# The last graph layer: W1c folded into the lower half of W2a, the nodes' own part moved into the last edge pass

**Profiler page.** The page is one execution under the profiler, slowest core; times in us unless marked ns, Lnnn a source line. Parts: engine busy times, 40 slices in busy tenths (PEclk is TensorE's granted clock), DMA queues, the critical chain, the costliest instruction groups (busy, mean ns, idle before and its releaser), DMA issues. The chain is left out here.

```text
span 16121.7 us, 259900 instructions
## 1 busy us (share of the span) xinstructions
PE 8240.4 (51%) x75452; PEld 7447.2 (46%) x75452; DVE 6705.2 (42%) x24185; ACT 5671.5 (35%) x13374; POOL 11290.4 (70%) x11862
## 2 busy tenths in 40 slices
PE   6555551566554753444432443441444444788886
PEld 4545541555554643333322333331444443777775
DVE  5555553777775863333344333334222224111112
ACT  2555551777774531222211222220211111333331
POOL 4777767677775457777767777767777773777773
PEclk9777765877887975666665666665555555999996
DMA  4444441322223743444432444432322221444441
GB/s 154 161 161 161 161 137 56 98 93 93 90 92 137 257 135 103 147 146 145 145 106 86 146 145 145 145 125 58 85 84 84 84 82 53 142 145 145 145 146 51
DMA packets 887810, 1965.20 MB, mean 122 GB/s; under 512 B 384390, under 2 KB 463440, under 8 KB 846481
## 3 DMA queue, kind: packets, MB, share of 16 engines
q1 hardware_dynamic: 418593, 797.27, 14.4%
q0 software_dynamic: 361120, 582.27, 14.3%
q10 hardware_dynamic: 107776, 582.40, 9.4%
HBM read 1095.90 MB, written 894.54 MB: 123 GB/s over the span
## 5 line engine op out<-in xcount | busy, mean ns | idle before, releaser
L112 POOL DMA_INDIRECT eg_got<-gat_table,eg_rows x4992 | 4726.6, 947 | 1541.5 <-issue 1494.8
L112 POOL DMA_INDIRECT e_got<-table,e_rows x3328 | 3159.5, 949 | 1029.9 <-issue 1004.0
L1321 PE MATMUL eg_ps_sum<-eg_got,eg_equal 128*128 128x136 f32 (+1 forms) x9984 | 2076.7, 383 | 274.1 <-DVE eg_got L1409 252.4
L1328 ACT ACTIVATE eg_outs<-eg_ps_sum 128x544 f32<-128x544 f32 (+1 forms) x1248 | 676.1, 542 | 4282.9 <-PE eg_ps_sum L1321 4270.6
L1321 PEld LDWEIGHTS eg_ps_sum<-eg_got,eg_equal 128*128 128x128 f32 x9984 | 1971.5, 292 | 337.5 <-ACT eg_outs L1328 182.8
L117 POOL DMA_INDIRECT sorted_rows<-sort_rows,sort_dest x1664 | 1621.2, 974 | 533.3 <-issue 499.2
L1353 PE MATMUL eg_small<-ident,eg_score 128*128 128x128 f32 (+1 forms) x312 | 138.6, 444 | 3176.0 <-DVE eg_score L1392 3176.0
L1353 PEld LDWEIGHTS eg_small<-ident,eg_score 128*128 128x128 f32 (+1 forms) x312 | 47.1, 151 | 3203.4 <-DVE eg_score L1392 3203.4
L1390 DVE TENSOR_TENSOR eg_diff<-eg_small,eg_got 128x128 f32<-128x128 f32 (+1 forms) x312 | 79.1, 254 | 2736.3 <-DMA eg_got<-gat_table,eg_rows 2736.3
L1587 DVE TENSOR_SCALAR e_got<-e_ps_second 128x512 f32<-128x512 f32 x416 | 287.8, 692 | 1828.8 <-PE e_ps_second L1570 1807.4
L567 PE MATMUL e_ps_sum<-e_got,e_equal 128*128 128x64 f32 x3328 | 630.2, 353 | 677.9 <-DMA e_got<-table,e_rows 677.9
(11 more groups left out here) (524 smaller groups left out, 21304.8 us busy)
## 6 DMA issues: line engine op xcount, KB each, us to landing
gat_out<-eg_outs ACTq DMA_DIRECT2D x208, 1152.0 KB
eg_equal_b<-equal_d SPq DMA_DIRECT2D x312, 512.0 KB
out<-e_outs ACTq DMA_DIRECT2D x208, 512.0 KB
out<-e_outs ACTq DMA_DIRECT2D x104, 1024.0 KB
values<-e_zeros_b SPq DMA_DIRECT2D x104, 768.0 KB
values_q<-e_zeros_b SPq DMA_DIRECT2D x104, 768.0 KB
sort_value<-values_q SPq DMA_DIRECT2D x104, 768.0 KB
e_value<-values SPq DMA_DIRECT2D x104, 768.0 KB
```

The source lines that it names most:

```text
L112: return e.indirect_dma_start(out, None, table, bass.IndirectOffsetOnAxis(ap=index, axis=0), **kw)
L1321: last_i = e.matmul(ps_sum[q % 2][:, i, 0:FG], equal[q % 4][:, i, :], got[k][:, t, :], start=True, stop=True)
L1328: e.activation(outs[k % 2][:, tiles, 0:FG], ps_sum[q % 2][:, :, 0:FG], ACT.Copy).then_inc(copied.sem, 1)
```

**Old kernel.**

| | us |
|---|---|
| median of the runs | 16102.5 |
| the profiled execution's span | 16121.7 |
| TensorE busy | 8240.4 (51%) |
| VectorE busy | 6705.2 (42%) |
| ScalarE busy | 5671.5 (35%) |
| GpSimd busy | 11290.4 (70%) |

**Computes.**

```python
h = relu(concatenate([x[sender], edge_attr]) @ W1a + b1a)
h = relu(h @ W1b + b1b)
upd = h @ W1c + b1c
sums = segment_sum(upd, receiver)
cnt = segment_sum(ones, receiver)
out = sums / maximum(cnt, 1.0)
agg2 = concatenate([x, out, u[batch]])
h2 = relu(agg2 @ W2a + b2a)
return h2 @ W2b + b2b
```

**Modification.** Since the sum over edges and the division by the count are linear, W1c (128 by 64) and the 64 lower rows of W2a that meet it are multiplied once on the chip into `w_join` (128 by 128). Ahead of the edge pass's loop, a prelude on TensorE, ScalarE and VectorE computes for every node x @ W2a[0:64] together with the terms of b2a, u and b1c (two added columns of `feat`, of ones and of min(count, 1)), writes it into `feat`, and adds b2b to x. The last stage then has two linear layers in place of three: `lin_m` with `w_join`, whose result is scaled by 1 / count and added to `feat`, and `lin_e` with W2b, where ScalarE's copy of the transposed tile applies the ReLU; both have two buffers of each kind. The weights are loaded in `g3c`, on the SyncE queue ahead of the loads that were there; W1c is read transposed, 64 by 128 elements of 4 bytes.

```diff
+        w_own, w_right, w_left, w_c_t, w_join, bias_e = own_weights
+        own_quads = [slice(t, min(t + QT, NT)) for t in range(0, NT, QT)]
+        K2 = D + 2
...
+        def pe_own_turn(e, b):
+            ts = own_quads[b]
+            if b >= 2:
+                e.wait_ge(own_down, b - 1)
+            for t in range(ts.start, ts.stop):
+                last_i = e.transpose(ps_first[b % 2][0:K2, t - ts.start, :], self.feat[:, t, 0:K2], self.ident[:, :])
+            last_i.then_inc(own_up, 1)
+
+        def pe_own(e, b):
+            ts = own_quads[b]
+            e.wait_ge(own_down, b + 1)
+            if b >= 2:
+                e.wait_ge(own_read, b - 1)
+            for i in range(ts.stop - ts.start):
+                last_i = e.matmul(ps_second[b % 2][:, i, :], h_t[b % 4][0:K2, i, :], w_own[:, :], start=True, stop=True)
+            last_i.then_inc(own_made, 1)
+
+        def act_own(e, b):
+            n = own_quads[b].stop - own_quads[b].start
+            e.wait_ge(own_up, b + 1)
+            if b >= 4:
+                e.wait_ge(own_made, b - 3)
+            e.activation(h_t[b % 4][0:K2, 0:n, :], ps_first[b % 2][0:K2, 0:n, :], ACT.Copy).then_inc(own_down, 1)
+
+        def dve_own(e, b):
+            n = own_quads[b].stop - own_quads[b].start
+            e.wait_ge(own_made, b + 1)
+            e.tensor_copy(self.feat[:, own_quads[b], :], ps_second[b % 2][:, 0:n, :]).then_inc(own_read, 1)
...
+            e.matmul(ps_sum[0][0:K2, 0, :], w_left[:, :], w_right[:, :], start=True, stop=True).then_inc(folded, 1)
+            e.matmul(ps_sum[1][:, 0, :], w_c_t[:, :], w_right[0:D, :], start=True, stop=True).then_inc(folded, 1)
+            e.wait_ge(widened, 2)
+            pe_own_turn(e, 0)
+            e.wait_ge(folds_read, 2)
+            for b in range(len(own_quads)):
+                if b + 1 < len(own_quads):
+                    pe_own_turn(e, b + 1)
+                pe_own(e, b)
+            e.wait_ge(own_read, len(own_quads))
             behind(e, pe_attr, pe_first, pe_second, pe_sum)
...
+            e.memset(self.feat[:, :, D:D + 1], 1.0).then_inc(widened, 1)
+            e.tensor_scalar(self.feat[:, :, D + 1], self.count[:, 0, :], 1.0, None, ALU.min).then_inc(widened, 1)
+            e.wait_ge(folded, 2)
+            e.tensor_copy(w_own[D:K2, :], ps_sum[0][D:K2, 0, :]).then_inc(folds_read, 1)
+            e.tensor_copy(w_join[:, :], ps_sum[1][:, 0, :]).then_inc(folds_read, 1)
+            for b in range(len(own_quads)):
+                dve_own(e, b)
+            e.tensor_tensor(self.x[:, :, :], self.x[:, :, :], across(bias_e[:, :], NT), ALU.add).then_inc(x_biased, 1)
...
+            for b in range(len(own_quads)):
+                act_own(e, b)
+            e.wait_ge(own_made, len(own_quads))
             behind(e, act_attr, act_relu, act_equal, act_copy)
...
             e.dma_start(b[:, :], ins["L3_gnn_b1b"].rearrange("(a n) -> a n", a=1).to_broadcast([3, H])).then_inc(w3_in, 16)
-            e.wait_ge(w3_cleared, 1)
+            e.dma_start(w_own[0:D, :], ins["L3_gnn_W2a"][0:D, :]).then_inc(w2_in, 16)
+            e.dma_start(w_right[0:D + 1, :], ins["L3_gnn_W2a"][D:H + 1, :]).then_inc(w2_in, 16)
+            e.dma_start(w_right[D + 1:D + 2, :], ins["L3_gnn_b2a"].rearrange("(a n) -> a n", a=1)).then_inc(w2_in, 16)
+            e.dma_start(w_c_t[:, :], ins["L3_gnn_W1c"].rearrange("h o -> o h")).then_inc(w2_in, 16)
+            e.dma_start(w_e[:, :], ins["L3_gnn_W2b"]).then_inc(w2_in, 16)
+            e.dma_start(bias_e[:, :], broadcast_row(ins["L3_gnn_b2b"], D)).then_inc(w2_in, 16)
+            e.wait_ge(w3_cleared, 3)
+            e.dma_start(w_left[0:D, D + 1:D + 2], ins["L3_gnn_b1c"].rearrange("(n a) -> n a", a=1)).then_inc(w2_in, 16)
+            e.dma_start(w_left[D:D + 1, D:D + 1], ins["L3_gnn_u"][0:1].rearrange("(n a) -> n a", a=1)).then_inc(w2_in, 16)
             for i in range(QT):
                 e.dma_start(w_attr[i * DE:(i + 1) * DE, i, :], ins["L3_gnn_W1a"][D:D + DE, :]).then_inc(w3_in, 16)
             close.sync(e)
             for j, ts in enumerate(CHUNKS):
                 lin_a.done(e, j)
...
+            e.wait_ge(w2_in, 8 * 16)
...
+            e.memset(w_left[:, :], 0.0).then_inc(w3_cleared, 1)
+            e.wait_ge(w3_cleared, 2)
+            e.memset(w_left[D:D + 2, D:D + 1], 1.0).then_inc(w3_cleared, 1)
             close.collect.vector(e)
...
-        lin_c = ChunkLinear(self, ph, "lin_c", agg[:, :, :], w_c[:, :], D, 3, lambda e, j: collect.ready(e, CHUNKS[j]), bufs=(2, 1))
-        lin_d = ChunkLinear(self, ph, "lin_d", both[:, :, :], w_d[:, :], H, 2, lambda e, j: lin_c.done(e, j), bufs=(2, 1))
-        lin_e = ChunkLinear(self, ph, "lin_e", self.feat[:, :, :], w_e[:, :], D, 2, lambda e, j: lin_d.done(e, j), bufs=(1, 1))
+        counted, x_out = ph.sem("counted"), ph.sem("x_out")
+        lin_m = ChunkLinear(self, ph, "lin_m", agg[:, :, :], w_join[:, :], H, 1, lambda e, j: collect.ready(e, CHUNKS[j]))
+        lin_e = ChunkLinear(self, ph, "lin_e", self.feat[:, :, :], w_e[:, :], D, 1, lambda e, j: lin_m.done(e, j), keep_as=ACT.Relu)
...
-            e.dma_start(w_c[:, :], ins["L3_gnn_W1c"]).then_inc(weights_in, 16)
...
-            e.wait_ge(weights_in, 128)
-            e.wait_ge(copied, 1)
-            in_steps(lambda j: lin_c.tensor(e, j), lambda j: lin_d.tensor(e, j), lambda j: lin_e.tensor(e, j))
-
-        def average(e, i, ts, n, ps):
-            m, bn = both[:, ts, D:H], bias_n[i % 2][:, 0:n, :]
-            e.tensor_tensor(m, ps, over(share[:, ts], D), ALU.mult).then_inc(lin_c.out, 1)
-            e.tensor_tensor(bn, across(bias_c[:, :], n), over(some[:, ts], D), ALU.mult).then_inc(lin_c.out, 1)
-            e.wait_ge(lin_c.out, 3 * i + 2)
-            e.tensor_tensor(m, m, bn, ALU.add).then_inc(lin_c.out, 1)
+            in_steps(lambda j: lin_m.tensor(e, j), lambda j: lin_e.tensor(e, j))
 
         def hidden(e, i, ts, n, ps):
-            f = self.feat[:, ts, :]
-            e.tensor_tensor(f, ps, across(bias_d[:, :], n), ALU.add).then_inc(lin_d.out, 1)
-            e.wait_ge(lin_d.out, 2 * i + 1)
-            e.tensor_scalar(f, f, 0.0, None, ALU.max).then_inc(lin_d.out, 1)
+            for k, t in enumerate(range(ts.start, ts.stop)):
+                last_i = e.scalar_tensor_tensor(self.feat[:, t, :], ps[:, k, :], share[:, t:t + 1], self.feat[:, t, :], ALU.mult, ALU.add)
+            last_i.then_inc(lin_m.out, 1)
 
         def finish(e, i, ts, n, ps):
-            x = self.x[:, ts, :]
-            e.tensor_tensor(x, ps, x, ALU.add).then_inc(lin_e.out, 1)
-            e.wait_ge(lin_e.out, 2 * i + 1)
-            e.tensor_tensor(x, x, across(bias_e[:, :], n), ALU.add).then_inc(lin_e.out, 1)
+            e.tensor_tensor(self.x[:, ts, :], ps, self.x[:, ts, :], ALU.add).then_inc(lin_e.out, 1)
 
         def vector(e):
             collect.vector(e)
             e.tensor_scalar(share[:, :], self.count[:, 0, :], 1.0, None, ALU.max).then_inc(counted, 1)
-            e.tensor_scalar(some[:, :], self.count[:, 0, :], 1.0, None, ALU.min).then_inc(counted, 1)
-            e.tensor_copy(both[:, :, 0:D], self.feat[:, :, 0:D]).then_inc(copied, 1)
+            e.wait_ge(counted, 1)
+            e.reciprocal(share[:, :], share[:, :]).then_inc(counted, 1)
             e.wait_ge(counted, 2)
-            e.reciprocal(share[:, :], share[:, :]).then_inc(counted, 1)
-            e.wait_ge(counted, 3)
-            e.wait_ge(weights_in, 128)
-            e.scalar_tensor_tensor(bias_d[:, :], w_u[:, :], u[:, :], bias_d[:, :], ALU.mult, ALU.add).then_inc(biased, 1)
-            e.wait_ge(biased, 1)
-            e.wait_ge(copied, 1)
-            in_steps(lambda j: lin_c.vector(e, j, average), lambda j: lin_d.vector(e, j, hidden),
-                     lambda j: lin_e.vector(e, j, finish))
+            in_steps(lambda j: lin_m.vector(e, j, hidden), lambda j: lin_e.vector(e, j, finish))
 
         def scalar(e):
-            in_steps(lambda j: lin_c.scalar(e, j), lambda j: lin_d.scalar(e, j), lambda j: lin_e.scalar(e, j))
+            in_steps(lambda j: lin_m.scalar(e, j), lambda j: lin_e.scalar(e, j))
...
             e.activation(self.turned_rows(b, ts)[:, 0:n, :], self.ps_t[b % self.n_t][0:self.K, 0:n, :],
-                         ACT.Copy).then_inc(self.kept, 1)
+                         self.keep_as).then_inc(self.kept, 1)
```

More of the change, by code:

```diff
@@ L1479, in gat_pass, with attr_pass @@
         ph.run(sync=sync, gpsimd=gpsimd, tensor=tensor, vector=vector, scalar=scalar)
-    def attr_pass(self, name, table, out, last, weights):
+    def attr_pass(self, name, table, out, last, weights, own_weights):
         ph = Phase(self.nc, name)
@@ L1491, in attr_pass @@
         w_attr, w_mid, b_rows, one_rows = weights
+        w_own, w_right, w_left, w_c_t, w_join, bias_e = own_weights
+        own_quads = [slice(t, min(t + QT, NT)) for t in range(0, NT, QT)]
+        K2 = D + 2
+        widened, folded, folds_read, own_up, own_down, own_made, own_read, x_biased = (
```

(43 more changed lines are left out.)

**Estimate beforehand.** The last stage was taken as bound by TensorE alternating with ScalarE and VectorE, the edge pass by GpSimd. The terms -118 + 5 + 15 gave about -98 us, so 16004 us, range 15973 to 16042 us.

**Effect.** Run time went down by 0.76%.

The changed kernel takes 15976.35 us (median of four runs, 15975.5 to 15981.7), against 16101.9 us for the kernel before in the same comparison: a ratio of 0.9924, with a 95% interval of 0.9912 to 0.9937, so 125.6 us less.

A forecast was written before the change was run, and what follows sets the result against it.

The forecast's parts named there:

- The mechanism: Last stage: TensorE alternating with ScalarE and VectorE binds it; one layer less and second buffers closing the gaps save 118 us.
- the two largest terms: Last stage, 118 us saved by one layer less and second buffers; closing stage, 15 us paid for loading transposed W1c.
- 113 us at the lower clock of TensorE: Last stage: about 10 us a layer per chunk, thirteen chunk-layers 130 us after about 15874 us, end at about 16009 us.
- 130 us where the gathers bind: Last stage at full clock: gathers, 18 us a chunk, bound it, and 130 us are saved.
- The step that was too cautious: Last stage: TensorE mostly at 1.2 GHz, a batch of four tiles at most 2.07 + 1.06 us, 113 us saved.
- 45 us as an upper bound: Closing stage: 8192 elements of transposed W1c at the mean packet's 0.089 us, spread over 16 engines; 15 us taken.
- The rival in which the load runs on one engine for 727 us: Closing stage: element-wise W1c load on one DMA engine delays everything, about 16710 us in all; chance of slower 0.04.
- For the pass 5 us were taken: Edge pass, bound by GpSimd: 5 us paid for the prelude's delay, with the bias addition on VectorE.
- the 43 to 78 us reckoned: Prelude before the edge pass: 25 batches take 43 us at full clock, up to 78 us at the lower.
- the buffers of gathered rows cover TensorE's delay: Edge pass: four groups of gathered rows, some 80 us, buffer the prelude's delay, leaving 5 us with the bias addition.

The follow-up runs named there:

- the five experiments: Changed kernel with old last-stage buffers 16038.54 us; third layer too 16106.41; b2b addition moved back 15999.6; no own-part batches 15991.77; neither addition nor batches in prelude 15963.13.

**Why the prediction was right, and where its terms were off.**

The forecast was 16004 us with a range of 15973 to 16042 us; 15976.35 us was measured, 3 us inside the low end. The mechanism held; the two largest terms were both off towards too slow a kernel, and it was the width of the range that took them up. The main cause is shown: the last stage was bound by TensorE alternating with ScalarE and VectorE through three layers (190.7 us of work, much of it at the lower clock, and 62.5 us of waits for these partners), and with two layers and second buffers it is bound by GpSimd's gathers, so that it takes 150.3 us in place of 285.5, which is 135 us less.

That the saving comes from the layer and the buffers together was right. With the old buffers put back the kernel kept 80.6 us of its 125.6 us; with a third layer put in besides, 12.7 us. In the last stage the layer is worth 68 us, the buffers 40 us, and the lighter finishing on VectorE, with the copy of `feat` and the bias work that went, 26 us. Layer and buffers belong together: the three layers held 3 + 3 + 2 PSUM tiles (the memory into which TensorE writes) and the two layers with second buffers hold 4 + 4, so the missing layer is what pays for the buffers.

The forecast took 118 us for this term, between 113 us at the lower clock of TensorE and 130 us where the gathers bind. The 113 us rested on 10 us for a layer of a chunk at the lower clock, 20 us for two. The rows it was built from, 2.07 + 1.06 us a batch and 3.5 batches, make 11 us, which over thirteen layers leaves a saving of about 100 us; this lower figure was reckoned wrong. The step that was too cautious is the lower clock: the granted clock of the stage rose from 0.58 to 0.75, two layers of a chunk took TensorE 13.1 us, and it then waited 5 to 6 us for the gathers of the next. With the gathers binding, 126 us from first to last and 24 us after them, the stage is at the far end of what was reckoned, and some us beyond: the gathers themselves run for 126.2 us in place of 130.8. Some 3 us of that are the copy of `feat` on VectorE, beside which one gather had taken 4.24 us in place of 1.00 and which is gone too.

For the load of the transposed W1c, 8192 elements, 15 us were taken, and 45 us as an upper bound from the mean packet. The loads that follow it were in 11 us after its issue, and the closing stage waits for its first gathers for longer than that: it takes 278.3 us before, 279.2 after, and 277.9 to 278.3 in the five experiments. So the load is hidden behind these gathers, and the term was oversized by 14 us or more; a packet of 4 bytes took about 0.013 us of one engine and not the 0.089 us of the mean packet. The rival in which the load runs on one engine for 727 us is out by the same figures.

For the pass 5 us were taken, and 8.0 us were paid, in two ways that stand in for one another. The addition of b2b on VectorE (6.7 us) held up one gather by 6.5 us. The prelude took TensorE 63 us, within the 43 to 78 us reckoned, so that it came to the gathered rows 58.8 us after the first gather, against 21.4 us before, and made GpSimd wait 1.5 us more. With the addition moved back to the end, the wait grew to 8.2 us; without the prelude's batches, the held-up gather alone cost 5.4 us; without both, nothing was held up and nothing waited. The forecast had said that the buffers of gathered rows cover TensorE's delay, and that holds but for a few us; that VectorE's addition would stop GpSimd outright was not in it. Behind the pass, up to the last stage, another 3.2 us were paid, whose cause stays open.

The sum by terms: 135.1 saved against 118, +0.8 against 15 in the closing stage, +6.7 against 5 for the pass with the stage behind it: -127.6 us by the profiles, -125.6 us by the timed runs, -98 us forecast. The 6.7 us flatter the change. In the execution that was profiled after it, undisturbed gathers ran 4.5 us faster over the pass (2076.0 against 2080.5 us), whatever the code; without that the pass and what follows it cost 8.0 + 3.2 = 11.2 us, twice the 5 us forecast.

**What to carry to other kernels.**

When the last stage alternates between engines, count chunk by chunk what each engine needs and what feeds the stage; here 18 us of gathers a chunk were the floor, and a layer less with a second pair of buffers was enough to reach it. Freed PSUM tiles are worth as much thought as freed work: of 135 us, 40 came from the buffers that the missing layer made room for.

Work that is moved ahead into a pass is free only as long as it leaves that pass's bottleneck alone. Look at which operations of the moved part run beside GpSimd's DMAs, and put a long VectorE addition with both inputs in SBUF where no gather runs; but look for the second cause behind it as well, since with the addition taken out alone 8.2 us were paid here in place of 8.0.

**What the runs showed of the hardware that was not expected.**

The clock of the same prelude differed between executions. Windows give the length, the busy times of TensorE, its weight loads, VectorE, ScalarE and GpSimd, the granted clock and the DMA share. First the middle of the prelude in the changed kernel with the second buffers of the last stage taken away:

```profile
13700.00:13720.00 20.00, 20.00 (x96) 19.03 (x95) 5.18 (x8) 4.75 (x8) 15.12 (x17) 0.50 0.19 55
```

Then the one in which a third layer was put in as well, whose edge pass is the same, from early in the prelude to its end:

```profile
13680.55:13690.00 9.45, 9.45 (x49) 8.96 (x48) 2.77 (x4) 2.37 (x4) 7.28 (x8) 0.54 0.92 339
13690.00:13700.00 10.00, 10.00 (x92) 10.00 (x91) 5.29 (x8) 4.17 (x8) 7.57 (x8) 1.00 0.19 54
13700.00:13714.50 14.50, 14.39 (x130) 14.20 (x128) 7.67 (x12) 6.31 (x11) 10.88 (x12) 1.00 0.19 54
```

In the first TensorE worked without a pause and was granted 0.50, that is 1.2 GHz, through the whole prelude of 63 us, as in the changed kernel itself and in the one with the addition moved back. In the second it worked just as steadily and was granted 2.4 GHz from about 13690 us on: the prelude ended some 24 us earlier against the first gather, and GpSimd's wait on the sums was 0 in place of 4.0 us. What made the difference is open.

A load of 8192 elements of 4 bytes took, with the eight small loads behind it, at most 11 us, where the mean packet of its queue would have made it 45 us; its own packets were through within 7 us of the issue.
